# Feed-forward inputs share buffers with the first attention, and part of the feed-forward stage's head moves into that attention's last pass

## The chip, the cores and the metric

One core of one Trainium2 chip. The metric is device time in microseconds (us) of one execution, the median over several runs. Six actors matter: TensorE (PE, with its weight loads shown as PEld), VectorE (DVE), ScalarE (ACT), GpSimd (POOL), SyncE (SP), which issues nearly all transfers, and the DMA engines that carry them out. Each engine works through its own list of instructions in order; engines wait for each other on semaphores.

## The reference, cut to what matters

Two layers, each a gated attention and a gated feed-forward, on `x` of 16 x 64 rows of 512 numbers:

```python
x = x + tanh(g_xattn[0]) * L0_xattn(layernorm(x), ctx)   # 8 heads, window of 16 taps
x = x + tanh(g_ffn[0])   * L0_ffn(layernorm(x))          # dense + per-sample adapters
x = x + tanh(g_xattn[1]) * L1_xattn(layernorm(x), ctx, ctx, mask)  # 32 q heads, 8 kv heads
x = x + tanh(g_ffn[1])   * L1_ffn(layernorm(x))          # top-2 of 4 low-rank experts

def L0_ffn(x, gate, kernel, bias, lora_A, lora_B, lora_A_shared, lora_B_shared):
    A_eff = einsum('bn,nri->bri', gate, lora_A)          # 8 samples, 16 adapters, rank 32
    B_eff = einsum('bn,nor->bor', gate, lora_B)
    delta = B_eff @ (A_eff @ x) + lora_B_shared @ (lora_A_shared @ x)
    return x @ kernel + bias + delta
```

## The kernel before, in words

The rows of `x` stay in SBUF as eight tiles of 128 rows (`x_all`). The program has three stages, each a block in which every engine has its own list; between two stages all engines meet. Stage one is the first attention (`layer_0_attention`, L150), which also computes the rotated keys and the values of the second attention and stores them to DRAM. Stage two is the feed-forward (`layer_0_ffn`, L746). Stage three is the second attention with the experts (`layer_1_attention`, L1199).

Stage one makes eight passes p = 0 to 7 over the tiles: pass 0 and pass 7 are written out, 1 to 6 are a loop. Each pass has two halves h of the softmax over windows. The chain of a half: PE computes scores (`score`), DVE limits them, takes the maximum and subtracts it (`less_max`, L470 to L476), ACT makes the exp (L309), DVE sums and inverts (`normalise`, L482 and L485), POOL divides (`divide`, L427), PE turns the blocks (`turn`, L594), ACT copies them (`keep_turned`, L315), PE multiplies with the values (`attend`, L617), DVE gathers the heads (`gather`, L497 and L500), PE projects out (`project_out`, L573), ACT adds the bias (`out_evacuate`, L304), POOL adds to `x` (`x_update`, L420). Half 1 of the last pass runs behind the loop, alone.

The adapters' effective matrices are the gates times the adapters. DVE writes the gates as blocks (`mix_gates`, four operations on L717, into `mix`), in the last pass, between `less_max(7, 1)` and `normalise(7, 1)`. PE multiplies `lora_A` with `mix` in four parts k (`effective_a`, L728; eight instructions each), and ACT copies each part away (`keep_a`, L734); that lies in the tail of stage one, in the order effective_a(0), turn, effective_a(1), attend, effective_a(2) and (3), project_out. `lora_B` with `mix` (`effective_b`, L887) comes in two halves at the head of stage two, and ACT copies each half away in four pieces (L825) into `b_all`.

Stage two, for each tile p: DVE takes the first norm's moments (`norm1.moments_of`, L124 to L130), POOL the root (L138), DVE applies (L142); PE transposes (`transpose`, L895), ACT copies (`transposed`, L807), PE multiplies with `a_all` (L903) and `kernel` (L912) (together `base`), then through `middle` (ACT, L813 and L816) with `b_all` (`lora`, L927); DVE adds to `x`, takes the second norm, PE transposes again (`again`, L922), ACT and DVE split the result into a high and a low part. Beside that ACT and POOL split the first part of `wq` for stage three (`wq_high` L1190, `wq_low` L1195), in `wq_low` one quarter per tile, behind tiles 0 to 3. PE's list begins effective_b(0), transpose(0), effective_b(1), base(0), transpose(1), lora(0), base(1). SP issues at the stage's head the loads of `kernel` and `B_shared`, then those of stage three.

At the start of stage one SP issues `x`, the context, the first part of `wk`, the transposed context and `wv`; the gates and the adapters come later, behind the rest of `x` (L261 and `FfnInputs.load`).

## Time and profile before

| | us |
|---|---|
| median of 3 runs | 814.81 (814.69 to 814.95) |
| the profiled execution | 815.85 |
| its span, first to last instruction | 813.9 |
| PE busy / DVE / ACT / POOL | 753.5 / 563.7 / 356.0 / 320.5 |
| mean granted clock of TensorE | 0.979 |
| stage two's first matmul starts at | 242.84 |
| stage three's first matmul starts at | 309.64 |

The profile is of one execution. Its timeline lists instructions with start, duration and, in brackets, the idle time of the engine in front of them and what ended it; equal neighbours are merged, and "x8" says how many. The view of stretches gives each engine's busy time, the clock that TensorE was granted (1.00 is 2.4 GHz, 0.50 is 1.2 GHz) and the traffic. Durations of one line in different places can differ where engines get in each other's way. The numbers of lines are those of the kernel before.

### The profile page before, as it was taken

Reading aid. Unit: us, or ns where it says so; the run is one execution under the profiler, and the core shown is the slowest. Engines: PE = TensorE matmul, PEld = TensorE weight load, DVE = VectorE, ACT = ScalarE, POOL = GpSimd, SP = SyncE. Lnnn points to the kernel's source line nnn. Section 1 sums busy time; section 2 is a strip of 40 time slices with the busy share of each in tenths; the row PEclk is TensorE's granted clock in tenths of the full one; section 3 lists DMA queues with packets and bytes.
Section 4 is the critical chain, followed back from the end, with each engine's and each line's share of the span. In section 5 each row is a group of like instructions: output and inputs, shape, how many; then the busy total and the mean of one; then the engine's idle time right before and its main releaser. Section 6 shows DMA issues by size and latency. Waiting matters only on the chain.

```text
span 813.9 us, 16294 instructions
## 1 busy us (share of the span) xinstructions
PE 753.5 (93%) x6156; PEld 571.7 (70%) x6156; DVE 563.7 (69%) x916; ACT 356.0 (44%) x652; POOL 320.5 (39%) x251
## 2 busy tenths in 40 slices
PE   4899999999969998789999999899899999999996
PEld 2687778777854556667777777677677677677684
DVE  4788789788944755774874865864955946946866
ACT  6557575667524223352444244344333433433322
POOL 2745754466522313451441533424424423423012
PEclk8899999999999999899999999999999999999999
DMA  8432201220019010120310310310400300200002
GB/s 298 159 108 78 77 26 52 77 77 36 18 55 255 16 40 21 56 71 4 105 52 1 103 52 0 104 51 0 136 19 29 126 0 26 77 0 27 1 1 104
DMA packets 35410, 51.63 MB, mean 63 GB/s; under 512 B 5675, under 2 KB 17963, under 8 KB 35379
## 3 DMA queue, kind: packets, MB, share of 16 engines
q1 hardware_dynamic: 35235, 50.93, 19.4%
q8 instruction: 19, 0.31, 0.2%
q10 hardware_dynamic: 144, 0.29, 0.1%
q14 instruction: 12, 0.10, 0.0%
HBM read 40.73 MB, written 10.49 MB: 63 GB/s over the span
## 4 chain that ended last, share of the span: by engine, by line
PE 38%; DVE 14%; issue 5%; ACT 3%; POOL 1%; DVEq 0%; ACTq 0%; POOLq 0%
PE att_a_ps L87 31%; PE g_o_ps L1630 4%; DVE g_S L1459 3%; DVE g_smax L1467 2%; ACT g_qsw L1274 2%; DVE g_S L1469 2%; PE g_s_ps L1650 2%; DVE all_x_all L1494 1%; DVE g_qT L1442 1%; DVE g_ssum L1473 1%; PE g_m_ps L1129 1%; DVE g_S L1477 1%; POOL g_wol L1382 1%; DVE g_qcos L1430 1%; ACT g_oh L1299 1%
## 5 line engine op out<-in xcount | busy, mean ns | idle before, releaser
L1376 POOL TENSOR_TENSOR g_qsw<-g_qsw,att_sinq 128x512 f32<-128x512 f32 x64 | 82.5, 1293 | 210.6 <-ACT g_qsw L1274 210.6
L87 PE MATMUL att_a_ps<-att_xTh,att_wql 128*128 128x512 f32 x256 | 104.9, 410 | 14.6 <-DVE g_qcos L1430 10.1
L1274 ACT ACTIVATE g_qsw<-att_a_ps 64x512 f32<-64x512 f32 x128 | 75.9, 593 | 83.1 <-PE att_a_ps L87 65.1
L87 PE MATMUL att_a_ps<-att_xTl,att_wqh 128*128 128x512 f32 x256 | 100.2, 391 | 0.0
L87 PE MATMUL att_a_ps<-att_xTh,att_wqh 128*128 128x512 f32 x256 | 100.1, 391 | 0.0
L87 PE MATMUL att_a_ps<-g_woh,g_ol 128*128 128x512 f32 x224 | 89.9, 401 | 1.8 <-POOL g_wol L1382 1.8
L87 PE MATMUL att_a_ps<-g_wol,g_oh 128*128 128x512 f32 x224 | 89.1, 398 | 0.0
L87 PE MATMUL att_a_ps<-g_woh,g_oh 128*128 128x512 f32 x224 | 89.1, 398 | 0.0
L1430 DVE TENSOR_TENSOR g_qcos<-att_a_ps,att_cosq 128x512 f32<-128x512 f32 x64 | 44.1, 689 | 57.8 <-ACT g_qsw L1274 57.7
L1494 DVE SCALAR_TENSOR_TENSOR all_x_all<-att_a_ps,all_small,all_x_all 128x512 f32<-128x512 f32 x64 | 47.8, 747 | 49.6 <-PE att_a_ps L87 49.6
L1299 ACT ACTIVATE g_oh<-g_o_ps 128x512 fp32r<-128x512 f32 x56 | 30.4, 596 | 103.4 <-PE g_o_ps L1630 103.2
L87 PEld LDWEIGHTS att_a_ps<-att_xTh,att_wql 128*128 128x128 f32 x256 | 48.2, 188 | 32.1 <-DVE g_qcos L1430 13.6
L1442 DVE TENSOR_TENSOR g_qT<-g_qcos,g_qsw 128x512 f32<-128x512 f32 x64 | 58.0, 907 | 17.2 <-POOL g_qsw L1376 16.9
L1382 POOL TENSOR_TENSOR g_wol<-att_wo_land,g_woh 128x512 fp32r<-128x512 f32 x28 | 41.1, 1502 | 60.8 <-ACT g_woh L1280 60.8
L427 POOL TENSOR_TENSOR a_S<-a_S,a_srec 128x1504 f32<-128x1504 f32 x16 | 43.5, 2720 | 53.3 <-DVE a_srec L485 53.3
L1285 ACT ACTIVATE g_S<-g_S 128x512 f32<-128x512 f32 x32 | 20.2, 633 | 87.7 <-DVE g_S L1469 87.7
L87 PEld LDWEIGHTS att_a_ps<-att_xTh,att_wqh 128*128 128x128 f32 x256 | 48.2, 188 | 10.5
L87 PEld LDWEIGHTS att_a_ps<-att_xTl,att_wqh 128*128 128x128 f32 x256 | 48.3, 189 | 8.7 <-issue 0.2
L1488 DVE TENSOR_TENSOR g_ol<-g_o_ps,g_oh 128x512 fp32r<-128x512 f32 x56 | 36.1, 686 | 24.6 <-ACT g_oh L1299 24.6
L87 PEld LDWEIGHTS att_a_ps<-g_woh,g_ol 128*128 128x128 f32 x224 | 42.4, 189 | 12.4 <-POOL g_wol L1382 2.2
L87 PEld LDWEIGHTS att_a_ps<-g_woh,g_oh 128*128 128x128 f32 x224 | 42.5, 190 | 10.3
L87 PEld LDWEIGHTS att_a_ps<-g_wol,g_oh 128*128 128x128 f32 x224 | 42.5, 190 | 10.0
(187 smaller groups left out, 1629.4 us busy)
## 6 DMA issues: line engine op xcount, KB each, us to landing
att_wq_land<-in_wq SPq DMA_DIRECT2D x8, 1024.0 KB, 6.0
att_wo_land<-in_wo SPq DMA_DIRECT2D x8, 1024.0 KB, 5.2
k_scratch<-a_krot SPq DMA_DIRECT2D x8, 512.0 KB, 2.6
v_scratch<-a_vrow SPq DMA_DIRECT2D x8, 512.0 KB, 3.6
att_kT<-k_scratch SPq DMA_DIRECT2D x8, 512.0 KB, 3.7
att_vr<-v_scratch SPq DMA_DIRECT2D x8, 512.0 KB, 3.3
a_ctx_t<-in_ctx SPq DMA_DIRECT2D x8, 256.0 KB, 3.7
a_land<-in_wk SPq DMA_DIRECT2D x8, 256.0 KB, 3.9
```

The source lines that it names most:

```text
L87: last = pe.matmul(out, w, m, start=(k == 0 and n == 0), stop=(k == k_steps - 1 and n == 2))
L427: pool.tensor_tensor(taps, taps, rows, ALU.mult).then_inc(s["norm"], 1)
L1274: act.activation(qsw[h:h + 64, i % 2], bank("q", i, first)[64 - h:128 - h, :], ACT.Copy)\
L1299: act.activation(oh[:, :, :, b], o_ps[b][:], ACT.Copy).then_inc(s["ohi"], 2)
L1376: pool.tensor_tensor(t, t, sinq[:].rearrange("p (o q) -> p o q", o=1).broadcast_to([P, D // SEQ, SEQ]), ALU.mult).then_inc(s["qsin"], 1)
L1382: pool.tensor_tensor(low[:, h], wo_land[:, h], high[:, h].bitcast(F32), ALU.subtract)\
L1430: dve.tensor_tensor(qcos[:, i % 2].rearrange(per_seq, q=SEQ), bank("q", i, first)[:].rearrange(per_seq, q=SEQ), cosq[:].rearrange("p (o q) ...
L1442: dve.tensor_tensor(qT[:, half * 8:half * 8 + 8, h, :], qcos[:, i % 2].rearrange(per_seq, q=SEQ), qsw[:, i % 2].rearrange(per_seq, q=SEQ), ...
L1459: last = dve.tensor_tensor(S[:, 2 * c + t], s_ps[c % 2][:, t * 2 * P:(t + 1) * 2 * P].rearrange("p (h n) -> p h n", h=2), cap[:, 2 * c + t ...
L1488: dve.tensor_tensor(ol[:, :, :, b], o_ps[b][:], oh[:, :, :, b].bitcast(F32), ALU.subtract).then_inc(s["olo"], 2)
L1494: dve.scalar_tensor_tensor(x_all[:, t], bank("out", t)[:], gates[:, 1:2], x_all[:, t], ALU.mult, ALU.add).then_inc(s["x"], 1)
L1630: last = pe.matmul(o_ps[b][:, t % 2].rearrange("p h q -> p (h q)"), vr[r, t, :], PT[r, t, :], start=True, stop=True)
```

## The change

- Buffers: `kernel`, `b_all`, the first norm's output `xn` and its small tiles, and two banks of PSUM move from stage two into `FfnInputs`, which lives throughout. Stage one's score tile `S` is now a view of `b_all`, its rotation tiles `ksw` and `krot` of `kern`, its `xn` and `kv_ps` are shared; stage three's `qT`, `S`, `PT`, `qcos` and `qsw` are views of `lora`, `kern` and `b_all`. Shapes and accesses stay.
- Loads: gates and `eye_r` are issued at the start, ahead of `wv`, on a semaphore of their own. `kernel` is issued when the last rotated keys are stored, `B_shared` when the last blocks are turned.
- `mix_gates` moves from the last pass to the first, between `k_evacuate(1)` and `normalise(0, 1)`.
- PE's tail: effective_a(0), effective_a(1), turn, effective_a(2), attend, effective_a(3), project_out, effective_b(0). PE's head of stage two: transpose(0), effective_b(1), base(0), transpose(1), lora(0), base(1).
- ACT: the first copies out of effective_b follow transposed(0), the second half transposed(1); the high part of `wq` follows transposed(2).
- First norms: moments of tiles 0 and 1 and the application for tile 0 move to DVE's list between gather(7, 0) and gather(7, 1); their roots, and the copies of the shared A, to POOL's list between divide(7, 1) and x_update(7).
- `wq_low` follows tiles 1 to 4 in place of 0 to 3.

```diff
-        xn = al.sb("xn", [P, D])
+        xn = ffn.xn
-        S = al.sb("S", [P, 2, STRIPS, PER_HALF, PITCH])
+        S = ffn.b_all[:].rearrange("p (h g) (i k) -> p h g i k", g=STRIPS, k=PITCH)
-        ksw, krot = al.sb("ksw", [P, 2, D]), al.sb("krot", [P, 2, D])
+        ksw, krot = ffn.kern[:, 0:2], ffn.kern[:, 2:4]
-        kv_ps = [al.ps("kv_ps0", [P, D]), al.ps("kv_ps1", [P, D])]
+        kv_ps = ffn.eff_ps
...
             sp.dma_start(x_all[:, 1], x_view[:, 1]).then_inc(s["x1_in"], 16)
+            ffn.load_gates(sp, a)
             for k in range(KT):
...
             sp.wait_ge(s["k_st"], 16 * GROUPS)
+            ffn.load_kern(sp, a)
+            sp.wait_ge(s["pt"], 2 * PAIRS * BANKS)
+            ffn.load_b(sp, a)
             sp.wait_ge(s["v_st"], 16 * GROUPS)
...
             body(PAIRS - 1, more=False)
             row_evacuate(PAIRS - 1, 1)
             ffn.keep_a(act, eff_ps[0], 0)
+            ffn.keep_a(act, eff_ps[1], 1)
             keep_turned(PAIRS - 1, 1)
-            ffn.keep_a(act, eff_ps[1], 1)
             ffn.keep_a(act, eff_ps[0], 2)
             ffn.keep_a(act, eff_ps[1], 3)
             out_evacuate(PAIRS - 1, s_ps[:, 0])
...
             body(PAIRS - 1, more=False)
+            for p in range(2):
+                ffn.norm1.root(pool, p)
+                if p == 0:
+                    ffn.copy_shared(pool)
             x_update(PAIRS - 1)
...
                 less_max(p, 1)
                 if more:
                     k_evacuate(p + 1)
-                else:
+                if not before:
                     ffn.mix_gates(dve)
                 normalise(p, 1)
...
             body(PAIRS - 1, more=False)
             gather(PAIRS - 1, 0)
+            dve.wait_ge(s["x_add"], 2)
+            for p in range(2):
+                ffn.norm1.moments_of(dve, x_all[:, p], p)
+                if p == 0:
+                    dve.wait_ge(s["l0q"], PAIRS)
+                    ffn.norm1.apply(dve, ffn.xn[:], x_all[:, 0], 0)
             gather(PAIRS - 1, 1)
...
             body(PAIRS - 1, more=False)
             pe.wait_ge(s["v0_ev"], PAIRS)
             ffn.effective_a(pe, eff_ps[0], 0)
-            turn(PAIRS - 1, 1)
             pe.wait_ge(s["v1_ev"], PAIRS)
             ffn.effective_a(pe, eff_ps[1], 1)
+            turn(PAIRS - 1, 1)
+            ffn.effective_a(pe, eff_ps[0], 2)
             pe.wait_ge(s["att"], 2 * PAIRS - 1)
             turned(PAIRS - 1, 1, more=False)
             attend(PAIRS - 1, 1)
-            ffn.effective_a(pe, eff_ps[0], 2)
             ffn.effective_a(pe, eff_ps[1], 3)
             project_out(PAIRS - 1, s_ps[:, 0])
+            ffn.effective_b(pe, 0)
...
+        self.kern = al.sb("kern", [P, KT, D])
+        self.b_all = al.sb("b_all", [P, PAIRS, D])
+        self.xn = al.sb("xn", [P, D])
+        self.norm1 = RowNorm(al, "norm1")
+        self.eff_ps = [al.ps(f"eff_ps{h}", [P, D]) for h in range(2)]
...
     def mix_gates(self, dve):
-        dve.wait_ge(self.loaded, 16 * self.LOADS)
+        dve.wait_ge(self.gates_in, 32)
...
         if k == 0:
             pe.wait_ge(self.mixed, LORA_CHUNKS)
+            pe.wait_ge(self.loaded, 16 * self.LOADS)
         after(pe, self.a_ev, max(k - 1, 0))
...
+    def effective_b(self, pe, h):
+
+        pe.wait_ge(self.a_ev, KT - 1 + h)
+        for c in range(LORA_CHUNKS):
+            last = pe.matmul(self.eff_ps[h][:], self.mix[:, c, h * HALF:h * HALF + HALF].rearrange("p b r -> p (b r)"),
+                             self.lora_b[:, c], start=(c == 0), stop=(c == LORA_CHUNKS - 1))
+        last.then_inc(self.b, 1)
...
+    def keep_b(self, act, h):
+        act.wait_ge(self.b, h + 1)
+        for q in range(HALF):
+            act.activation(self.b_all[0:RANK, h * HALF + q], self.eff_ps[h][q * RANK:q * RANK + RANK], ACT.Copy)\
+               .then_inc(self.b_ev, 1)
...
+    def copy_shared(self, pool):
+        pool.wait_ge(self.loaded, 16 * self.LOADS)
+        for k in range(KT):
+            pool.tensor_copy(self.a_all[:, k, :, RANK:], self.a_shared[:, k].rearrange("p (o r) -> p o r", o=1)
+                             .broadcast_to([P, PAIRS, RANK])).then_inc(self.shared, 1)
...
+    def load_gates(self, sp, a):
+        sp.dma_start(self.gcol[:], a["gate"].rearrange("(c p) b -> p c b", p=P)).then_inc(self.gates_in, 16)
+        sp.dma_start(self.eye_r[:], a["eye_r"]).then_inc(self.gates_in, 16)
+
+    def load_kern(self, sp, a):
+        sp.dma_start(self.kern[:], a["kernel"].rearrange("(k p) o -> p k o", p=P)).then_inc(self.kern_in, 16)
+
+    def load_b(self, sp, a):
+        sp.dma_start(self.b_all[RANK:INNER], a["B_shared"].rearrange("r (o n) -> r o n", o=1)
+                     .broadcast_to([RANK + 1, PAIRS, D])).then_inc(self.b_in, 16)
...
     def load(self, sp, a):
-        for tensor, view in ((self.gcol[:], a["gate"].rearrange("(c p) b -> p c b", p=P)),
-                             (self.eye_r[:], a["eye_r"]),
-                             (self.lora_a, a["lora_A"].rearrange("(c p) i -> p c i", p=P)),
+        for tensor, view in ((self.lora_a, a["lora_A"].rearrange("(c p) i -> p c i", p=P)),
                              (self.lora_b, a["lora_B"].rearrange("(c p) o -> p c o", p=P)),
...
-        t2_ps = al.ps("t2_ps", [P, KT, P])
+        t2_ps = ffn.eff_ps[0][:].rearrange("p (k n) -> p k n", k=KT)
...
-            sp.dma_start(kern[:], a["kernel"].rearrange("(k p) o -> p k o", p=P)).then_inc(s["kern_in"], 16)
-            sp.dma_start(b_all[RANK:INNER], a["B_shared"].rearrange("r (o n) -> r o n", o=1)
-                         .broadcast_to([RANK + 1, PAIRS, D])).then_inc(s["b_in"], 16)
             att.load_first(sp, a)
...
-            norm1.start(pool)
             norm2.start(pool)
-            norm1.root(pool, 0)
-            norm1.root(pool, 1)
-            for k in range(KT):
-                pool.tensor_copy(a_all[:, k, :, RANK:], ffn.a_shared[:, k].rearrange("p (o r) -> p o r", o=1)
-                                 .broadcast_to([P, PAIRS, RANK])).then_inc(s["shared"], 1)
...
-            for p in range(KT):
+            for p in range(KT + 1):
                 tile(p)
-                att.wq_low(pool, 0, [p])
-            with pool.Fori(KT, PAIRS - 2) as p:
+                if p:
+                    att.wq_low(pool, 0, [p - 1])
+            with pool.Fori(KT + 1, PAIRS - 2) as p:
                 tile(p)
...
-            for h in range(2):
-                act.wait_ge(s["eff"], h + 1)
-                for q in range(HALF):
-                    act.activation(b_all[0:RANK, h * HALF + q], out_ps[q * RANK:q * RANK + RANK, h], ACT.Copy)\
-                       .then_inc(s["eff_ev"], 1)
-                if h == 0:
-                    transposed(0)
+                act.activation(xTh[:, :, ds(p * P, P)], t2_ps, ACT.Copy).then_inc(s["hi"], 1)
+
+            transposed(0)
+            ffn.keep_b(act, 0)
             middle(0)
             transposed(1)
+            ffn.keep_b(act, 1)
+            middle(1)
+            high(0)
+            transposed(2)
             att.wq_high(act, 0)
-            with act.Fori(1, PAIRS - 1) as p:
+            with act.Fori(2, PAIRS - 1) as p:
                 middle(p)
                 high(p - 1)
                 transposed(p + 1)
...
-            for p in range(2):
-                norm1.moments_of(dve, x_all[:, p], p)
-                apply1(p)
+            apply1(1)
             tile(0, before=False)
...
-            effective_b(0)
             transpose(0)
-            effective_b(1)
-            pe.wait_ge(s["eff_ev"], HALF)
-            pe.wait_ge(s["shared"], KT)
-            pe.wait_ge(s["kern_in"], 16)
+            ffn.effective_b(pe, 1)
+            pe.wait_ge(ffn.shared, KT)
+            pe.wait_ge(ffn.kern_in, 16)
             base(0)
             transpose(1)
             pe.wait_ge(s["ones"], 1)
-            pe.wait_ge(s["b_in"], 16)
+            pe.wait_ge(ffn.b_in, 16)
+            pe.wait_ge(ffn.b_ev, HALF)
             lora(0)
-            pe.wait_ge(s["eff_ev"], 2 * HALF)
             base(1)
             again(0)
             transpose(2)
+            pe.wait_ge(ffn.b_ev, 2 * HALF)
             lora(1)
...
-        self.a_ps = [al.ps("a_ps0", [P, D]), al.ps("a_ps1", [P, D])]
+        self.a_ps = [al.ps("a_ps0", [P, D]), bank]
...
-        qT = al.sb("qT", [P, BATCH, GH, SEQ])
-        qcos, qsw = al.sb("qcos", [P, 2, D]), al.sb("qsw", [P, 2, D])
-        S = al.sb("S", [P, PAIRS, 2, P])
+        qT = ffn.lora[:].rearrange("p c (b h q) -> p (c b) h q", h=GH, q=SEQ)
+        qcos, qsw = ffn.b_all[:, 4:6], ffn.b_all[:, 6:8]
+        S = ffn.kern[:].rearrange("p k (u h n) -> p (k u) h n", u=2, h=2)
         smax, ssum, srec = (al.sb(n, [P, PAIRS, 4]) for n in ("smax", "ssum", "srec"))
-        PT = al.sb("PT", [P, PAIRS, 2 * P])
+        PT = ffn.b_all[:, 0:4].rearrange("p a (t n) -> p (a t) n", t=2)
```

## Rows read from the trace of the kernel before

**Rows 1.** The page's first part: busy time, share of the span and instructions of each engine.

```profile
PE 753.5 (93%) x6156; PEld 571.7 (70%) x6156; DVE 563.7 (69%) x916; ACT 356.0 (44%) x652; POOL 320.5 (39%) x251
```

**Rows 2.** Timeline, tail of the first attention: start, us, engine, line, operation, count, [idle, releaser].

```profile
222.21 3.62 DVE L717 TENSOR_TENSOR ffn_mix<-ffn_gcol,ffn_eye_r 128x256 f32<-128x256 f32 x4
222.36 1.51 ACT L309 ACTIVATE a_S<-a_S 128x1504 f32<-128x1504 f32 x1
225.75 1.71 DVE L482 TENSOR_REDUCE a_ssum<-a_S 128x32 f32<-128x1504 f32 x1
225.97 1.97 PE L728 MATMUL a_kv_ps<-ffn_mix,ffn_lora 128*128 128x256 f32 x8 [0.65 <-DVE ffn_mix L717]
227.93 2.71 POOL L427 TENSOR_TENSOR a_S<-a_S,a_srec 128x1504 f32<-128x1504 f32 x1 [3.05 <-DVE a_srec L485]
230.69 1.97 PE L594 MATMUL a_s_ps<-all_small,a_S 128*128 128x128 f32 x16 [2.75 <-POOL a_S L427]
232.50 1.89 PE L728 MATMUL a_kv_ps<-ffn_mix,ffn_lora 128*128 128x256 f32 x8
234.32 1.16 PE L617 MATMUL a_o_ps<-a_PT,a_vT 47*32 47x128 f32 x64
236.05 1.52 DVE L500 SCALAR_TENSOR_TENSOR a_att<-a_o_ps,all_small,a_att 128x256 f32<-128x256 f32 x3
238.96 1.03 PE L573 MATMUL a_s_ps<-a_att,a_w_diag 128*128 128x256 f32 x4
240.88 1.26 POOL L420 TENSOR_TENSOR all_x_all<-all_x_all,a_otmp 128x512 f32<-128x512 f32 x1 [10.24 <-ACT a_otmp L304]
```

**Rows 3.** Stretches: length, busy us (instructions) by engine, granted clock, DMA share, GB/s.

```profile
240.00:242.80 2.80, 0.00 (x0) 0.00 (x0) 0.00 (x0) 0.78 (x1) 1.26 (x1) 1.00 0.00 0
244.00:246.00 2.00, 2.00 (x4) 0.81 (x3) 1.24 (x3) 0.00 (x0) 0.55 (x1) 0.50 0.68 214
...
362.00:367.00 5.00, 5.00 (x15) 3.97 (x16) 2.65 (x3) 0.11 (x1) 2.40 (x2) 0.66 0.65 210
393.00:413.00 20.00, 17.32 (x186) 13.88 (x185) 18.39 (x33) 8.52 (x17) 9.04 (x8) 1.00 0.37 114
```

**Rows 4.** Timeline, head of the feed-forward stage and its first tiles.

```profile
242.84 5.37 PE L887 MATMUL f_out_ps<-ffn_lora,ffn_mix 128*128 128x512 f32 x8 [2.85 <-PEq L152]
242.87 0.69 DVE L125 BATCH_NORM_STATS2 f_norm_stats<-all_x_all 128x6 f32<-128x512 f32 x1
244.71 0.55 DVE L142 TENSOR_SCALAR f_xn<-all_x_all,f_norm_moments,f_norm_rstd 128x512 f32<-128x512 f32 x1 [0.74 <-POOL f_norm_rstd L138]
246.47 0.55 POOL L138 TENSOR_TENSOR f_norm_rstd<-f_norm_moments,f_norm_power 128x1 f32<-128x1 f32 x1 [1.80 <-DVE f_norm_moments L130]
248.05 0.60 PE L895 MATMUL f_t_ps<-all_small,f_xn 128*128 128x128 f32 x4
248.49 3.60 PE L887 MATMUL f_out_ps<-ffn_lora,ffn_mix 128*128 128x512 f32 x8
252.12 2.43 ACT L825 ACTIVATE f_b_all<-f_out_ps 32x512 f32<-32x512 f32 x4 [0.82 <-PE f_out_ps L887]
257.92 2.18 ACT L1190 ACTIVATE att_wqh<-att_wq_land 128x512 fp32r<-128x512 f32 x4
258.12 1.07 PE L903 MATMUL f_ax_ps<-ffn_a_all,f_xnT 128*128 128x64 f32 x8
...
267.85 1.41 DVE L142 TENSOR_SCALAR f_xn<-all_x_all,f_norm_moments,f_norm_rstd 128x512 f32 x1 [0.73 <-POOL f_norm_rstd L138]
```

**Rows 5.** Start: one stretch, two of the timeline, L717's shortest/median/longest in ns.

```profile
18.00:20.00 2.00, 2.00 (x5) 1.59 (x6) 1.97 (x2) 2.00 (x4) 0.07 (x1) 0.50 0.03 9
21.65 1.05 ACT L375 ACTIVATE a_wvh<-a_PT 128x1024 fp32r<-128x1024 f32 x1
42.74 1.72 DVE L482 TENSOR_REDUCE a_ssum<-a_S 128x32 f32<-128x1504 f32 x1 [3.26 <-ACT a_S L309]
L717 DVE TENSOR_TENSOR ffn_mix<-ffn_gcol,ffn_eye_r x4: 411/958/1523, 222.2 to 225.4; 128x256 f32<-128x256 f32 x4
```

40 lines of the change are left out of this document (17 added, 23 removed).

## Prediction, made before the changed kernel was run

> **What bounds the kernel now.** I read the page first: TensorE (PE) is busy 93% of the span [rows 1], so what a change is worth is what it takes from PE's idle time or gives back of PE's clock, at the place where it acts. The chain that ended last goes back only to the second attention, so for the seam between first attention and feed-forward I read the timeline there, and then the stretches with PE's granted clock. The reader should see three things in [rows 2]. After attend(7,0) PE stands until DVE has made `mix` (L717, 3.62 us in all), and DVE's sum for the last softmax (L482) stands behind that same `mix`: exp on ACT ended at 222.36+1.51 = 223.87, the sum began at 225.75. Then PE stands 2.75 us until POOL has divided and the last turn can start (230.69). Last, from the end of project_out (238.96+1.03 = 239.99) until 242.84 [rows 4] PE does nothing: ACT adds the bias, POOL adds to x (ends 240.88+1.26 = 242.14), all engines meet, and 0.70 us later the next stage starts. That stage begins at a granted clock of 0.50, the lower of the two levels (1.2 of 2.4 GHz), where it had been 1.00 in the idle stretch in front [rows 3]: effective_b(0) takes 5.37 us, effective_b(1), the same eight matmuls, 3.60 us [rows 4]. From there to the end of the stage PE has no gap worth a term, so whatever brings base(1) forward brings the end forward.
>
> **The change part by part.** Times are those of the profiled execution.
>
> *Mix gates leaves the last pass.* The sum can start with exp's end, 223.9 instead of 225.75. From sum to divide is 2.18 us (225.75 to 227.93), the divide takes 2.71: it ends at 223.9+2.2+2.7 = 228.8 instead of 230.64. PE no longer waits for `mix` either: effective_a(0) starts behind attend(7,0), which ends at 225.97-0.65 = 225.32.
>
> *Order of the tail on PE.* effective_a(1) goes ahead of the turn. At 1.9 us each (1.97 and 1.89 in the rows), effective_a(0) and (1) run from 225.3 to 229.1, over the divide; so PE and no longer POOL sets the turn, at 229.1 instead of 230.69. The turn's end is 231.1. effective_a(2) takes the place beside ACT's copies of the turned blocks that effective_a(1) had, so attend(7,1) starts at 229.1 + (234.32-230.69 = 3.63) = 232.7 and ends at 233.9. effective_a(3) follows, to 235.8. DVE's gather behind attend ends at 236.05+1.52 = 237.57 now, 2.09 after attend's end at 235.48; so at 236.0 after the change. project_out therefore waits for DVE, about 0.2, and runs 236.0 to 237.0, where it was 238.96 to 239.99 behind two effective_a's. All of this rests on [rows 2].
>
> *effective_b(0) moves ahead of the meeting of engines.* It runs while ACT and POOL finish the last tile (bias, add: 240.88+1.26-239.99 = 2.15 us). At the full clock it costs 3.60: PE ends at 240.6, POOL at 239.2. So PE is the last to arrive; I keep the 0.70 us and start the new stage at 241.3 instead of 242.84. This part alone loses part of what the tail gained, since it makes the tail longer; it pays in the stage behind.
>
> *The stage's head.* What stays of it is transpose(0), effective_b(1), base(0), transpose(1), lora(0): from 248.05 to base(1) at 258.12 is 10.07 us, all at the full clock [rows 4]. So base(1) starts at 241.3+10.1 = 251.4: 6.7 us earlier. Does the clock stay up? The stretch before the fall had 2.85 us without a matmul; after the change the longest gap between 225.3 and the stage's start is the meeting itself, 0.7. I take the fall as gone. Of the 6.7 us, 5.37-3.60 = 1.77 is the clock, the rest idle time of PE.
>
> *Loads.* kernel and B_shared were issued by SP at the stage's head; now kernel is issued behind the last k store and B_shared behind the last turn (231.1), so there are over 15 us for each until base(0) and lora(0) read them. On SP, B_shared's wait holds back only the wait for the v store and the next stage's loads, which stand behind the meeting anyway. Cost nothing; the cover is those 15 us.
>
> *First norms.* Moments, root and apply of tile 0 and moments and root of tile 1 took from 242.87 to 246.47+0.55 = 247.0, 4.2 us [rows 4], DVE and POOL in turn. In the new place they begin when gather(7,0) is done, about 228.0 (1.8 earlier than now), and root(0) is queued behind the divide (228.8): DVE is through at about 232.2, with 1.7 us to spare before gather(7,1) at 233.9, which is queued behind them on DVE. On POOL the add to x is queued behind root(1) and the copies of the shared A; they end by 234, the add is due at 238. Cost nothing; if the cover goes, gather and all behind it are late one to one. In the old place they lay beside effective_b(0), so no gain either.
>
> *keep_b(1) on ACT* now lies between transposed(1) and middle(1), where the splitting of wq lay: 2.43 against 2.18 [rows 4]. Ends 0 and 0.25; I take 0.1, since PE has half of base(1)'s matmuls to do before it needs that copy.
>
> *Splitting of wq moves one tile later.* Where POOL makes the low part of wq, DVE's second norm took 1.41 us [rows 4]; without POOL beside it the same operation takes 0.55 (L142 at 244.71). Four tiles carry it before and after, but the first had more room than the fifth will have. Ends 0 and 0.9; I take 0.2.
>
> *mix gates in the first pass.* It lies behind k_evacuate(1), where DVE is idle for 3.26 us until exp ends at 42.74 [rows 5]. Four operations cost between 4 x 0.411 = 1.6 us (hidden, 0) and 4 x 1.523 = 6.1 us (2.8 too long), as the shortest and longest were. POOL is busy in that stretch as it was at the old place, so I take the old sum, 3.62: 0.4 too long, of which PE sees perhaps 0.3. On the short and long operations: the row shows 411 ns and 1523 ns for the same work, the long ones beside POOL. The Trainium skill ("SBUF — State Buffer", section "SBUF: two separate sides") says that a DVE operation with two SBUF inputs and GpSimd take a shared port pair in turn for whole instructions, the loser blocked. The four would then alternate with POOL's operations there, and an estimate by that page puts each at the wait for a whole POOL operation, so the cost nearer to the upper end than to 0.3; the row's median of 958 ns, 3.8 us for four, speaks for less.
>
> *Gate loads at the start.* Two small loads are now issued by SP ahead of wv. All loads of the start are over by 18 us (DMA share 0.03 from there), and ACT reads the last part of wv at 21.65 with no idle time in front [rows 5]. A delay of up to 3.6 us is covered; beyond that it counts one to one. I take 0. The Trainium skill ("DMA: Bandwidth & Descriptors", its opening table) wants 512 bytes or more for line rate, less being read, modified and written; the gates are rows of 32 bytes. By it these loads are slow for their size; no row shows their price alone, and only if they cost more than 3.6 us would the sum move.
>
> *Memory.* The tiles that now share buffers keep their shapes and their engines' access; the rows show no operation whose time would depend on the address. Bound: 0.
>
> **Sum.** 6.7 - 0.1 - 0.2 - 0.3 = 6.1 us. The span goes from 813.9 to 807.8, the profiled execution from 815.85 to 809.75. The median of the runs, 814.81, lies 1.04 below that execution; the same step gives 808.7.
>
> **The rivals.**
> *The clock still falls at the seam*, or a new fall comes in its place: 1.77 lost, 810.5. For it: the tail is still thin in matmuls beside the loops. Against: PE's longest gap falls from 2.85 to 0.7. Chance 0.09.
> *One fall less behind the seam.* The second attention has falls of its own (0.66 in the mean from 362 to 367 [rows 3]), and everything there shifts by 6 us; each is worth about as much, 1.8: 806.9. Chance 0.10.
> *A wait takes the place of the one removed*: norms late on DVE, so gather(7,1) late, or `mix` in the first pass at its upper end. Each 1 to 2.8 us: 809.7 to 811.5. For it: DVE, POOL and DVE again stand in a chain with 1.7 us to spare. Chance 0.12; a third of it above 811.
> *The change does not do what it says*: PE does the same work, and if the last turn were bound by something that the profile does not name, only the clock would come back: 813.0. Chance 0.04.
> *Slower.* The second attention's groups each begin with PE waiting on DVE's softmax: of 20 us PE is busy 17.3, at a clock of 1.00 [rows 3], and six groups of the loop look alike. If the shift made the clock fall there in each of the six, at 1.77 each, that is 10.6 us: 819.3. It decides from four falls on (7.1 against 6.1). Against: the six stand at different distances from the start and none fell. Chance 0.03.
>
> **How the numbers follow.** The forecast, 807.8 to 809.7, has 0.62. The likeliest time is 808.7. The low end takes in all small costs at 0 and one fall less: 808.7-0.6-1.8 = 806.3. The high end takes `mix` at its upper end (2.5 more): 811.2. That leaves out the top of the third rival, the fourth and the slower one, 0.11 and a little of the forecast. A measurement of this kernel can tell about 0.2%, 1.6 us, from no change. Faster by more: forecast, the first three rivals, part of the fourth, 0.94; within: 0.03; slower: 0.03.
>
> **What would show it.** Right: DVE's last sum directly behind exp; the last turn about 1.6 earlier; project_out near 236; effective_b(0) at 3.6 us and no granted clock below 1.00 between 240 and 260; base(1) near 251.4; the first full pass of the loop no later than before by more than 0.4. Wrong: DVE's gather(7,1) waiting for its own engine; PE waiting in base(0) on a load or on ACT; DVE's sum in the first pass later by over 1 us; a new stretch at 0.50 in the second attention.

## The result and the profile after

The changed kernel took 806.38 us (median of four: 809.58, 806.10, 806.65, 805.35) beside 814.88 for the kernel before: a ratio of 0.988, 95% interval 0.984 to 0.992. Two more comparisons (e1 and e9) gave 0.991 (0.9885 to 0.9932) and 0.991 (0.9878 to 0.9933). The forecast of 808.7, a ratio of 0.9925, lies just above the first of these intervals and just inside the other two. The time was 2.3 us below the forecast, at the very low end of its range (806.3). By the ratio it lies below the range, whose low end is 0.9896 of the 814.81 of before.

Now the profile after. The page's first part shows PE as busy as before [rows 1]:

```profile
PE 753.6 (93%) x6156; PEld 572.5 (71%) x6156; DVE 564.4 (70%) x916; ACT 355.3 (44%) x652; POOL 320.5 (40%) x251
```

The tail of the attention and the head of the feed-forward stage, in the timeline of the profiled execution after (start, us, engine, line, operation, count, idle and releaser), answer to [rows 2, 4]:

```profile
223.05 1.50 ACT L313 ACTIVATE ffn_b_all<-ffn_b_all 128x1504 f32<-128x1504 f32 x1
224.59 1.72 DVE L491 TENSOR_REDUCE a_ssum<-ffn_b_all 128x32 f32<-128x1504 f32 x1 [1.63 <-ACT ffn_b_all L313]
224.87 1.16 PE L632 MATMUL a_o_ps<-a_PT,a_vT 47*32 47x128 f32 x64
225.96 3.72 PE L751 MATMUL ffn_eff_ps<-ffn_mix,ffn_lora 128*128 128x256 f32 x16
226.77 2.71 POOL L432 TENSOR_TENSOR ffn_b_all<-ffn_b_all,a_srec 128x1504 f32<-128x1504 f32 x1 [1.41 <-DVE a_srec L494]
229.54 1.97 PE L609 MATMUL a_s_ps<-all_small,ffn_b_all 128*128 128x128 f32 x16
233.17 1.16 PE L632 MATMUL a_o_ps<-a_PT,a_vT 47*32 47x128 f32 x64
236.48 1.13 PE L588 MATMUL a_s_ps<-a_att,a_w_diag 128*128 128x256 f32 x4 [0.23 <-DVE a_att L509]
237.44 3.60 PE L759 MATMUL ffn_eff_ps<-ffn_lora,ffn_mix 128*128 128x512 f32 x8
241.37 0.63 PE L926 MATMUL f_t_ps<-all_small,ffn_xn 128*128 128x128 f32 x4 [0.33 <-PEq L152]
241.83 3.60 PE L759 MATMUL ffn_eff_ps<-ffn_lora,ffn_mix 128*128 128x512 f32 x8
245.27 1.00 PE L934 MATMUL f_ax_ps<-ffn_a_all,f_xnT 128*128 128x64 f32 x8
...
251.01 1.09 PE L934 MATMUL f_ax_ps<-ffn_a_all,f_xnT 128*128 128x64 f32 x8
```

The reader should see five steps of the prediction. DVE's sum (224.59) stands directly behind exp. effective_a(0) and (1), sixteen matmuls at L751, run over POOL's divide, and the turn follows them without a gap. project_out waits 0.23 us for DVE. effective_b(0) takes 3.60 us, not 5.37, and ends 0.33 us before the next stage. base(1), the last line, starts at 251.01. The forecast's 251.4 looks close only because attend(7,0) came 0.7 us later in this execution than in the profile of before (224.87, 224.17).

The stretches of the same execution (length, busy us and instructions by engine, granted clock, DMA share, GB/s) show where the clock is up and where a new fall lies, at the start of the second attention (302.67 after). The last line is the same place in the kernel before, where that stage starts at 309.64:

```profile
250.00:260.00 10.00, 10.00 (x44) 5.64 (x43) 6.64 (x21) 6.60 (x14) 1.10 (x3) 1.00 0.53 194
303.00:308.00 5.00, 5.00 (x13) 3.84 (x13) 1.82 (x3) 0.83 (x2) 1.29 (x1) 0.50 0.31 82
```

```profile
310.00:315.00 5.00, 5.00 (x24) 4.12 (x23) 2.89 (x5) 1.99 (x4) 2.36 (x2) 1.00 0.36 85
```

The seam is clean, but at the start of the second attention the clock fell where it had not before. So the span, 807.8, is only 6.1 us shorter than the 813.9 of before, although base(1) comes 7.1 us earlier, while the other three executions after were 3.1 to 4.5 us shorter than the profiled one. That the profiled execution's span is the forecast's 807.8 to the tenth is luck: the seam gave more than forecast, and the new fall took some of it back. That raised the question: how much is the seam, and how much are clock falls that come and go?

Every execution enters the seam at a different time, so I count from the start of attend(7,0), the 64 matmuls at L632 (L617 before), to base(1):

| profile | attend(7,0) | stage starts | base(1) | attend to base(1) |
|---|---|---|---|---|
| before | 224.17 | 242.84 | 258.12 | 33.95 |
| before again (e2) | 224.85 | 243.50 | 258.77 | 33.92 |
| after | 224.87 | 241.37 | 251.01 | 26.14 |
| after again (e1) | 224.04 | 240.53 | 250.17 | 26.13 |
| after, third (e9) | 224.50 | 241.00 | 250.63 | 26.13 |

The seam gives 7.8 us in each pair. It had been forecast to give 6.7.

### The profile page after: what moved, and what is told of

Its sections match the earlier page's. It is cut to its first block, busy times and chain, and to the rows that moved or that the text cites. A ratio compares the mean times of both kernels' runs of the same rounds, so it can differ in the third digit from the quotient of the medians.

```text
span 807.8 us, 16284 instructions
## 1 busy us (share of the span) xinstructions
PE 753.6 (93%) x6156; PEld 572.5 (71%) x6156; DVE 564.4 (70%) x916; ACT 355.3 (44%) x652; POOL 320.5 (40%) x251
## 4 chain that ended last, share of the span: by engine, by line
PE 38%; DVE 14%; issue 5%; ACT 3%; POOL 1%; DVEq 0%; ACTq 0%; POOLq 0%
PE ffn_eff_ps L87 15%; PE att_a_ps L87 15%; PE g_o_ps L1661 4%; DVE ffn_kern L1490 3%; DVE g_smax L1498 2%; ACT ffn_b_all L1305 2%; DVE ffn_kern L1500 2%; PE g_s_ps L1681 2%; DVE ffn_lora L1473 2%; DVE all_x_all L1525 1%; DVE g_ssum L1504 1%; DVE ffn_kern L1508 1%; PE g_m_ps L1159 1%; DVE ffn_b_all L1461 1%; POOL g_wol L1413 1%
## 5 line engine op out<-in xcount | busy, mean ns | idle before, releaser
L1407 POOL TENSOR_TENSOR ffn_b_all<-ffn_b_all,att_sinq 128x512 f32<-128x512 f32 x64 | 82.3, 1291 | 212.1 <-ACT ffn_b_all L1305 212.1
L1473 DVE TENSOR_TENSOR ffn_lora<-ffn_b_all 128x512 f32<-128x512 f32 x64 | 58.1, 908 | 17.1 <-POOL ffn_b_all L1407 16.8
L87 PE MATMUL att_a_ps<-att_xTh,att_wql 128*128 128x512 f32 x128 | 52.1, 407 | 11.9 <-DVE ffn_b_all L1461 9.5
L87 PE MATMUL ffn_eff_ps<-att_xTh,att_wql 128*128 128x512 f32 x128 | 53.8, 420 | 2.6 <-PEq L799 1.7
L87 PE MATMUL ffn_eff_ps<-att_xTh,att_wqh 128*128 128x512 f32 x128 | 51.0, 399 | 0.0
L87 PE MATMUL ffn_eff_ps<-att_xTl,att_wqh 128*128 128x512 f32 x128 | 51.0, 398 | 0.0
L87 PE MATMUL att_a_ps<-att_xTl,att_wqh 128*128 128x512 f32 x128 | 50.2, 392 | 0.0
L87 PE MATMUL att_a_ps<-att_xTh,att_wqh 128*128 128x512 f32 x128 | 50.1, 391 | 0.0
L87 PE MATMUL att_a_ps<-g_woh,g_ol 128*128 128x512 f32 x112 | 45.0, 402 | 0.6 <-DVE ffn_b_all L1461 0.6
L87 PE MATMUL att_a_ps<-g_woh,g_oh 128*128 128x512 f32 x112 | 44.3, 395 | 0.0
```

Source lines behind the costliest of these rows:

```text
L87: last = pe.matmul(out, w, m, start=(k == 0 and n == 0), stop=(k == k_steps - 1 and n == 2))
L1407: pool.tensor_tensor(t, t, sinq[:].rearrange("p (o q) -> p o q", o=1).broadcast_to([P, D // SEQ, SEQ]), ALU.mult).then_inc(s["qsin"], 1)
L1473: dve.tensor_tensor(qT[:, half * 8:half * 8 + 8, h, :], qcos[:, i % 2].rearrange(per_seq, q=SEQ), qsw[:, i % 2].rearrange(per_seq, q=SEQ), ...
```

## The experiments

Theory A: the seam is a sum of parts that each show in the rows, 7 to 8 us, and the rest is falls of the clock elsewhere that differ from execution to execution. Its rivals B, C and D and the narrower theories E and F are told in the expectations. Times are medians; the ratio is to the kernel before on the same chip.

**e1, e2: both kernels again.** No edit.

> The changed kernel again, unaltered, for how its executions scatter. Theory A (the seam gives 7 to 8 us, and the rest of the result is stretches of half clock that come and go elsewhere, each worth 1.7 to 3.4 us): the times spread over about 3 us, the mean granted clock of an execution goes with its time, and the profiled execution has its half-clock stretches in other places than the first profile (that had 29 to 35.6, 302 to 308.6, 332.9 to 336.9, 796.9 to 800.3). Rival B (the seam alone gives all of 8.5 us): the times agree within 1 us near 806.2, and no stretch moves. Both expect about 0.989 of the time before.

> The kernel before again, unaltered, beside the others of this chip. Both theories expect 814.8 us and a ratio of 1.000. Theory A expects some spread of times here too, smaller than in the changed kernel if the runs so far (814.69 to 814.95) are typical; rival B expects none. It also sets how large a difference this comparison can tell from nothing.

e1: 807.96 us, 805.6 to 811.2 over six executions, ratio 0.991 (0.9885 to 0.9932). e2: 816.78 us, 814.6 to 818.3, ratio 1.000 (0.998 to 1.001). The scatter is wider than A said (5.6 us for about 3), and wider in the kernel before than expected: over the chips of these experiments it ran from 812.3 to 823.0 (73 executions, median 816.7), so the 814.7 to 815.0 of the three runs shown were a lucky narrow sample. The half-clock stretches of e1 lie at 13.8 to 23.6, 30.8 to 34 and 327 to 335; those at 302 and 797 are gone. B falls. But A's other claim fails here: in e1 the mean granted clock of an execution does not go with its time (both 805.6 and 811.2 had 0.986). Some falls cost nothing, as e11 shows.

**e3: mix alone.** The kernel before with this part only:

```diff
             sp.dma_start(x_all[:, 1], x_view[:, 1]).then_inc(s["x1_in"], 16)
+            ffn.load_gates(sp, a)
...
-                else:
+                if not before:
                     ffn.mix_gates(dve)
```

> The kernel before with one part of the change alone: the gate loads at the start and mix gates in the first pass. Theory A, by the steps of the prediction: DVE's last sum directly behind exp (about 224 instead of 225.75), the last divide and so the last turn 1.8 us earlier (about 228.9), the stage behind it 1.8 us earlier, minus up to 0.3 for mix in the first pass: 813.0 to 813.3. Rival C (part of what the change gained beyond the forecast comes from mix being cheaper in its new place and from loads at the start): 812.5 or less. Rival D (gate loads at the start or mix in the first pass cost what the last pass gains): 814.5 or more, with the score matmuls of the start or DVE's first sum later by over 1 us.

813.80 us, ratio 0.996 (0.995 to 0.998). The stage starts 16.81 us behind attend(7,0) instead of 18.67: the 1.8 of the prediction. The whole gain was 2.9 us by the ratio, with 1.2 of uncertainty either way, so C is not excluded by the time; the rows of the first pass, below, speak against it, since mix costs there rather than gains. They also show D's sign, a later sum, but the time is not D's.

```profile
240.57 6.67 PE L892 MATMUL f_out_ps<-ffn_lora,ffn_mix 128*128 128x512 f32 x8 [2.85 <-PEq L152]
257.14 1.08 PE L908 MATMUL f_ax_ps<-ffn_a_all,f_xnT 128*128 128x64 f32 x8
```

base(1), the second line, is only 0.57 us nearer to attend(7,0) (223.76) than before, 33.38 for 33.95, because in this execution effective_b(0) ran at half clock to its end: 6.67 us for 5.37. So the old seam is not the same in every execution, and the 7.8 us hold for the two profiles of the kernel before, both with 5.37.

**e4: effective_b(0) back at the stage's head.**

```diff
             project_out(PAIRS - 1, s_ps[:, 0])
-            ffn.effective_b(pe, 0)
...
+            ffn.effective_b(pe, 0)
             transpose(0)
```

> The changed kernel with effective_b(0) put back at the head of the feed-forward stage, ahead of transpose(0). Theory A: the stage starts about 0.7 us earlier, then effective_b(0) stands in its head: 3.6 us if the clock stays up (2.9 slower than the changed kernel, about 809.3), 5.4 us with the clock at half again, as in the kernel before (4.6 slower, about 811). The clock falls if an idle stretch of over 2 us at the seam is what brings it down. Rival B (moving effective_b(0) was worth little, the gain is in the tail): under 1.5 slower.

810.24 us, ratio 0.993 (0.991 to 0.995). In the timeline the idle stretch and the fall are back:

```profile
239.66 5.37 PE L758 MATMUL ffn_eff_ps<-ffn_lora,ffn_mix 128*128 128x512 f32 x8 [2.50 <-PEq L152]
...
254.47 1.09 PE L933 MATMUL f_ax_ps<-ffn_a_all,f_xnT 128*128 128x64 f32 x8
```

attend(7,0) was at 224.42, so attend to base(1) is 30.05 us, 3.91 more than after; 1.77 of it is the clock (5.37 for 3.60), the other 2.14 the cover behind ACT's bias and POOL's add, which the forecast had put at 2.15. This run's own rival, under 1.5, falls in the rows. Only this execution was profiled. Of the six, three with a mean granted clock of 0.981 to 0.983 took 811.0 to 812.2 us, and three with 0.986 to 0.992 took 809.0 to 809.5, near the 811 and 809.3 expected with and without the fall; so the fall may not come every time.

**e5: the old order of the tail.** On ACT the copies move back with it.

```diff
             ffn.effective_a(pe, eff_ps[0], 0)
+            turn(PAIRS - 1, 1)
             ffn.effective_a(pe, eff_ps[1], 1)
-            turn(PAIRS - 1, 1)
-            ffn.effective_a(pe, eff_ps[0], 2)
...
             attend(PAIRS - 1, 1)
+            ffn.effective_a(pe, eff_ps[0], 2)
             ffn.effective_a(pe, eff_ps[1], 3)
```

> The changed kernel with the old order of the tail on TensorE and ACT: the last turn ahead of effective_a(1), effective_a(2) and (3) together ahead of project_out. Theory A (the seam's gain is a sum of parts that each show in the rows: about 1.9 from mix, 1.6 from this order, 3.9 from effective_b(0), 0.4 from the head): the time from attend(7,0) to project_out grows from 11.61 to about 12.9, the stage starts 1.3 later, the kernel is 1.3 to 1.6 slower than the changed one. Rival (the order is worth nothing, since POOL's divide sets the turn anyway): project_out within 0.3 of where it was, same time.

809.55 us, ratio 0.991 (0.988 to 0.994). attend(7,0) at 224.01:

```profile
228.68 1.97 PE L609 MATMUL a_s_ps<-all_small,ffn_b_all 128*128 128x128 f32 x16 [1.59 <-POOL ffn_b_all L432]
...
236.96 1.03 PE L588 MATMUL a_s_ps<-a_att,a_w_diag 128*128 128x256 f32 x4
...
241.74 0.63 PE L926 MATMUL f_t_ps<-all_small,ffn_xn 128*128 128x128 f32 x4 [0.33 <-PEq L152]
```

project_out comes 12.95 us behind attend(7,0) instead of 11.61, the stage 1.23 later than after. PE waits 1.59 us for the divide, which effective_a(1) covers in the changed order. The time, within its interval, cannot tell 1.3 us; the rows do, and the rival (within 0.3) falls.

**e6: TensorE kept busy ahead of the old stage.** The kernel before, with nine matmuls of 128x512 into a bank that nobody reads then (keep_busy issues the given number of them):

```diff
             project_out(PAIRS - 1, s_ps[:, 0])
+            keep_busy(pe, s_ps[:, 1], ctxTh, 9)
```

> The kernel before with nine matmuls of 128x512 added on TensorE behind project_out, about 2.1 us of work in the 2.85 us in which TensorE stood idle ahead of the feed-forward stage; nobody reads what they write. Theory A (the idle stretch is what brings the clock down in the stage's head): no granted clock below 1.00 between 240 and 260, effective_b(0) at 3.60 instead of 5.37, the kernel 1.77 faster than before, about 0.9978. Rival (the clock falls for another reason, and in the changed kernel it only happened not to): effective_b(0) stays at 5.37 or more, same time or slower.

815.46 us, ratio 0.998 (0.996 to 1.000).

```profile
228.90 3.27 PE L600 MATMUL a_s_ps<-all_small,a_S 128*128 128x128 f32 x16 [2.75 <-POOL a_S L433]
...
239.51 2.43 PE L94 MATMUL a_s_ps<-a_ctxTh 128*128 128x512 f32 x9
242.75 3.67 PE L894 MATMUL f_out_ps<-ffn_lora,ffn_mix 128*128 128x512 f32 x8 [0.81 <-PEq L158]
```

The head has its full clock: idle 0.81 us instead of 2.85, effective_b(0) at 3.67. Yet attend to base(1) is 33.94 us, as before, because in this execution the clock fell at the other idle stretch, in front of the turn (3.27 us for 1.97, and 2.30 for 1.89 behind it). That fall came some 10 us ahead of the added matmuls (239.51), so they cannot have brought it. With the same idle 2.75 us the turn kept its clock in before and in e2. So e6 alone does not show that the added matmuls held the clock up in the head: an execution that had its fall earlier may have had none there anyway, and the rival is not excluded. e4 and e7 speak for A, since each puts an idle stretch back into the changed kernel and has the fall again. The change removed both stretches (2.75 and 2.85).

Over all profiles the rows at the stage's head agree: with 2.50 to 2.85 us of idle ahead of its first matmuls the clock fell in five of five (before, e2, e3, e4, e7), with 0.33 to 0.81 in none of nine (after, e1, e5, e6, e8 to e12). At the turn they do not: with 2.75 it fell in one of three (e6, not before and e2).

**e7: first norms back at the stage's head.** moments, root and apply, and the copies of the shared A, moved out of the tail into the next stage.

```diff
             gather(PAIRS - 1, 0)
-            dve.wait_ge(s["x_add"], 2)
-            for p in range(2):
-                ffn.norm1.moments_of(dve, x_all[:, p], p)
...
+            norm1.moments_of(dve, x_all[:, 0], 0)
+            apply1(0)
+            norm1.moments_of(dve, x_all[:, 1], 1)
             apply1(1)
```

> The changed kernel with the first norms (and the copies of the shared A on POOL) back at the head of the feed-forward stage. The prediction priced moving them at nothing because in the kernel before they lay beside effective_b(0). Theory A: without effective_b(0) in that place the first transpose waits for them, 2.4 us by the rows of before (from 242.84 to the end of the first apply at 245.26): about 2.4 slower than the changed kernel if the clock holds, up to 4.2 with the clock at half for the two effective_b. It also tells whether the meeting of the engines is 0.33 (as in the changed kernel) or 0.70 (as before) with these operations out of the tail. Rival (the norms are hidden wherever they stand): same time.

811.31 us, ratio 0.993 (0.991 to 0.996).

```profile
242.88 1.12 PE L922 MATMUL f_t_ps<-all_small,ffn_xn 128*128 128x128 f32 x4 [2.79 <-DVE ffn_xn L142]
243.79 4.73 PE L749 MATMUL ffn_eff_ps<-ffn_lora,ffn_mix 128*128 128x512 f32 x8
```

attend(7,0) was at 223.91 and base(1) at 254.10: 30.19 us, 4.06 more than after, the upper end: 2.46 is idle time (2.79 for 0.33), the other 1.6 the clock. The move that the prediction priced at nothing is the one without which moving effective_b(0) gives nothing back: e4, with the norms moved and effective_b(0) not, has 30.05.

**e8: TensorE kept busy in the changed kernel, first try.**

```diff
+                    keep_busy(pe, o_ps[:, 0], ctxTh, 8)
                     pe.wait_ge(s["wv_lo_a"], KT // 2)
...
+            keep_busy(pe, t1_ps[:].rearrange("p k n -> p (k n)"), xTh, 3)
             again(PAIRS - 1)
+            keep_busy(pe, t1_ps[:].rearrange("p k n -> p (k n)"), xTh, 5)
...
                         pe.wait_ge(s["qrot"], QT * g + GH * (1 + c // 2))
+                    if c == 2 and not late(g):
+                        keep_busy(pe, o_ps[0][:].rearrange("p t h q -> p (t h q)"), xTh, 18)
```

> The changed kernel with matmuls added where TensorE stands idle ahead of a stretch at half clock: eight in the first pass ahead of the wait for the low part of wv, eight at the end of the feed-forward stage, eighteen in the first group of the second attention ahead of its wait for the first softmax; nobody reads what they write. Theory A (idle stretches bring the clock down, and each fall costs TensorE 1.6 to 3 us where it bounds): no granted clock below 1.00 at 29 to 35, 302 to 308 and 332 to 337, 2 to 4 us faster than the changed kernel, about 0.986 of before. Rival (the added matmuls delay as much as the clock gives back, or the falls only move): within 1 us of the changed kernel, or slower.

811.96 us, ratio 0.994 (0.992 to 0.996): no faster than the changed kernel. It looks slower beside the 0.991 of e1 and e9, but those are other chips and the intervals overlap. The profiled execution has a mean granted clock of 0.997 and took 809.9 us; of the twelve, the six at 0.993 or more took 809.1 to 811.7, the six at 0.987 or less 812.3 to 813.0. The eighteen stood behind the wait instead of in it, ran at half clock, and pushed the scores back:

```profile
329.52 5.88 PE L94 MATMUL g_o_ps<-att_xTh 128*128 128x512 f32 x18 [4.23 <-DVE ffn_lora L1482]
335.32 2.09 PE L1662 MATMUL g_s_ps<-att_kT,ffn_lora 128*64 128x64 f32 x64
```

**e9 to e11: mix moved to the very start, and TensorE kept busy, second try.** In the profiles so far, mix in the first pass took 3.8 to 4.95 us. e3 and e6 have falls in the same places of the start (14 to 21, none at 28 to 35), and differ there in mix and its two loads alone. First e6, which has mix late, then e3:

```profile
40.59 1.72 DVE L488 TENSOR_REDUCE a_ssum<-a_S 128x32 f32<-128x1504 f32 x1 [2.41 <-ACT a_S L315]
53.58 2.00 PE L589 MATMUL a_s_ps<-a_kpad,a_qx 32*128 32x47 f32 x64
```

```profile
38.08 4.95 DVE L719 TENSOR_TENSOR ffn_mix<-ffn_gcol,ffn_eye_r 128x256 f32<-128x256 f32 x4
38.42 1.48 POOL L412 TENSOR_TENSOR a_ksw<-a_ksw,all_small 128x512 f32<-128x512 f32 x1
39.97 1.35 POOL L416 TENSOR_TENSOR a_krot<-a_krot,a_ksw 128x512 f32<-128x512 f32 x1
41.29 1.45 POOL L407 TENSOR_TENSOR a_wl<-a_land,a_wh 128x512 fp32r<-128x512 f32 x1
42.95 1.71 DVE L483 TENSOR_REDUCE a_ssum<-a_S 128x32 f32<-128x1504 f32 x1
54.94 2.00 PE L584 MATMUL a_s_ps<-a_kpad,a_qx 32*128 32x47 f32 x64
```

The three lines of POOL show it busy beside mix. The sum is 2.36 us later, and PE's fourth score 1.36. Where the clock falls at 28 to 35, exp itself comes later, and the same mix is almost hidden: the sum at 43.81 after, at 43.39 in e2. Theory E says that this price depends on the fall. e10 gives the loads to ACT's queue and puts mix where DVE and POOL are idle:

```diff
-            ffn.load_gates(sp, a)
...
             act.dma_start(small[:], a["small"]).then_inc(s["small_in"], 16)
+            ffn.load_gates(act, a)
...
-                if not before:
-                    ffn.mix_gates(dve)
...
+            ffn.mix_gates(dve)
             dve.wait_ge(s["zeroed"], 3)
             k_evacuate(0)
```

e11 is e10 with the matmuls of e8, fifteen instead of eighteen in the second attention and now ahead of its wait.

> The changed kernel, unaltered, beside the next three on one chip. Both theories expect about 0.990 of the time before (0.9882 and 0.9909 so far), with attend(7,0) to base(1) at 26.1 us as in the two profiles so far (33.9 in the kernel before).

> The changed kernel with mix gates moved once more: its two small loads are issued by ACT behind its own first load, and DVE makes mix at the very start, where it stands 3.7 us idle between its first norm (7.1) and the first evacuation of k (10.8), with POOL almost idle beside it. Theory E (the price of mix in the first pass depends on TensorE's clock: where the clock falls there at 28 to 35, DVE waits for exp anyway and mix is hidden; where it does not, DVE sets the pace and mix costs 1.4 us, 54.94 against 53.58 for the fourth score of the runs with early and late mix): mix takes 1.7 to 2.5 us at the start and delays nothing, attend(7,0) lies near 222.4 in a run without a fall at 28 to 35 and near 224.2 in one with it; 0 to 1.4 us faster than the changed kernel by run, 0.5 to 1 in the median. Rival (mix is hidden in both places, the differences at attend(7,0) are from the start): same time, attend(7,0) between 223.8 and 224.9.

> The last kernel with matmuls added that nobody reads, to keep TensorE busy: eight in the first pass ahead of the wait for the low part of wv, eight at the end of the feed-forward stage, fifteen in the first group of the second attention, this time ahead of its wait for the rotated q, so that they lie in the idle stretch and not behind it (eighteen behind it cost 4.3 us). Theory E: no granted clock below 1.00 at 28 to 35, 302 to 308 and 327 to 338; attend(7,0) near 222.4, the second scores of that group 2.08 instead of 3.68; 3 to 5 us faster than the changed kernel, near 0.984 of before. Rival (the falls only move to the next idle stretch, as one did in the kernel before with nine matmuls added): within 1.5 us of the changed kernel.

e9 808.64 us, ratio 0.991 (0.988 to 0.993); e10 807.02, 0.990 (0.987 to 0.9925); e11 806.58, 0.988 (0.986 to 0.991). The mix of e10, as one group in the view of its tile (shortest, median and longest in ns), then its first pass:

```profile
L738 DVE TENSOR_TENSOR ffn_mix<-ffn_gcol,ffn_eye_r x4: 411/416/1486, 7.0 to 9.1; 128x256 f32<-128x256 f32 x4
```

```profile
40.63 1.72 DVE L491 TENSOR_REDUCE a_ssum<-ffn_b_all 128x32 f32<-128x1504 f32 x1 [2.41 <-ACT ffn_b_all L313]
...
53.57 2.00 PE L597 MATMUL a_s_ps<-a_kpad,a_qx 32*128 32x47 f32 x64
```

The half of E that this execution can test holds: without a fall at 28 to 35, sum and score stand where e6 had them, and attend(7,0) at 222.40, as the 222.4 expected. The other half, 224.2 with a fall, was not profiled. The median is 1.6 us below e9's, more than the 0.5 to 1 expected, but the two scatter over each other. e11, and last the same two rows of scores in e1:

```profile
321.91 2.08 PE L1661 MATMUL g_s_ps<-att_kT,ffn_lora 128*64 128x64 f32 x64
323.92 3.69 PE L94 MATMUL g_o_ps<-att_xTh 128*128 128x512 f32 x15
329.03 2.09 PE L1661 MATMUL g_s_ps<-att_kT,ffn_lora 128*64 128x64 f32 x64 [1.42 <-DVE ffn_kern L1498]
332.31 0.50 PE L87 MATMUL att_a_ps<-att_xTh,att_wql 128*128 128x512 f32 x1 [1.19 <-POOL att_wql L1233]
339.34 0.50 PE L87 MATMUL att_a_ps<-att_xTh,att_wql 128*128 128x512 f32 x1 [0.83 <-DVE ffn_b_all L1469]
386.46 2.09 PE L1661 MATMUL g_s_ps<-att_kT,ffn_lora 128*64 128x64 f32 x64 [0.79 <-DVE ffn_kern L1498]
```

```profile
329.72 3.68 PE L1651 MATMUL g_s_ps<-att_kT,ffn_lora 128*64 128x64 f32 x64 [4.98 <-DVE ffn_kern L1490]
387.15 2.08 PE L1651 MATMUL g_s_ps<-att_kT,ffn_lora 128*64 128x64 f32 x64 [0.79 <-DVE ffn_kern L1490]
```

None of the three falls is there, and the scores take 2.09 us instead of the 3.68 of e1. Two of the three (28 to 35 and 302 to 308) were missing in e10 too, without added matmuls, so only the third can be put down to them. And from these scores to those of the next group it is 57.43 us (329.03 to 386.46), exactly as in e1 with its fall (329.72 to 387.15): in e11 PE waits 1.19 us for POOL and 0.83 for DVE where e1 waits for neither. Other engines set the pace there, and the clock is worth nothing. attend(7,0) came at 222.99, not near 222.4: the eight added matmuls of the first pass put the fourth score at 54.15 instead of 53.57. So e11 gained 2.1 us in the median on e9, not the 3 to 5 expected, and its executions lie closer together (805.6 to 807.3, e9 806.7 to 810.1). It is the best kernel of the study on its chip; the lead over e10, 0.4 us, is no more than chance.

**e12: keep_b(1) ahead of middle(0) again on ACT.**

```diff
             ffn.keep_b(act, 0)
+            ffn.keep_b(act, 1)
             middle(0)
             transposed(1)
-            ffn.keep_b(act, 1)
```

> The changed kernel with one edit undone: keep_b(1) on ACT again directly behind keep_b(0), ahead of middle(0), as in the kernel before. The prediction charged 0.1 us for moving it; the rows after show the head 0.43 shorter from transpose(0) to base(1). Theory F (in the old place its 2.4 us hold back ACT's copy of ax, for which the third quarter of base(0) waits): base(0) to base(1) 6.2 instead of 5.74, ACT's copy of ax at the end of keep_b(1), the kernel 0.4 slower than the changed one, too little for the times to show. Rival (the head is shorter for the earlier norms or loads): base(0) to base(1) stays at 5.74.

808.92 us, ratio 0.991 (0.988 to 0.994).

```profile
244.28 1.00 PE L934 MATMUL f_ax_ps<-ffn_a_all,f_xnT 128*128 128x64 f32 x8
244.48 2.43 ACT L766 ACTIVATE ffn_b_all<-ffn_eff_ps 32x512 f32<-32x512 f32 x4 [0.53 <-PE ffn_eff_ps L759]
...
246.93 0.22 ACT L854 ACTIVATE f_ax<-f_ax_ps 128x64 f32<-128x64 f32 x1
247.21 1.13 PE L943 MATMUL f_out_ps<-ffn_kern,f_xnT 128*128 128x512 f32 x2 [0.16 <-ACT f_ax L854]
```

F holds: ACT's copy of ax stands behind keep_b(1), PE waits for it, and base(0) to base(1) (at 250.44) is 6.16 us instead of 5.74; attend to base(1) is 26.56, 0.42 more than after. The time, as expected, does not show it.

## Why the prediction came out 2.3 us high

*The seam, 6.7 forecast, 7.8 measured.* Right in mechanism, part by part: mix 1.86 at the stage's start (e3; forecast 1.8 at the sum); order of the tail 1.23 (e5); effective_b(0) 3.91 (e4), its clock 1.77 of it as forecast. With the 0.42 of e12 and the 0.37 of the meeting, both below, the parts make 7.79, so next to nothing of the seam is left over. project_out came 11.61 behind attend(7,0); the forecast's 236.0 is 11.8. Two terms were mis-sized:

- *The meeting of engines.* I kept the 0.70 us between the last engine's end and the next stage; it measured 0.33 after and in e1, e5 and e8 to e12, and 0.35 even in e4, where POOL was last as before. That is 0.37. What shortened it is not settled. In e7, with the norms back at the head, it is 0.28 from PE's end to POOL's first operation, and 0.29 after; but PE arrives last in both. No run has POOL last in the changed kernel without the moved norms, so they are not excluded.
- *The head, 10.07 carried over, 9.64 measured.* I copied the old duration and then charged 0.1 for moving keep_b(1). The old row already held a wait on ACT's copy of ax behind keep_b(1), 0.16 as the profile shows it and 0.43 from start to start. The move removed it. The step "Ends 0 and 0.25; I take 0.1" excluded a gain without a reason; e12 gives it, 0.42.

These make 0.8 of the 1.1; the rest, 0.3, is the tail: project_out 0.2 earlier than forecast, and effective_b(0) starting 0.96 behind it, not 1.0.

*Small costs, 0.6 forecast.* The splitting of wq: base(1) to the second attention's first matmul is 51.66 us after (251.01 to 302.67) and 51.52 before: 0.14 for the 0.2 and the 0.1 together. mix in the first pass: 0.02 to 0.25 where the clock falls at 28 to 35 (after against e2, e4 against before, by attend(7,0)), 1.4 where it does not (e3 against e6). For the shorter fall at 30 to 35 that e1, e5, e7, e9 and e12 have, no run without mix gives the price. The forecast named the whole range, 0 to 2.8, but made the price of DVE's own row; what decides, as far as these two pairs show, is whether PE or DVE sets the pace of that pass, and that changes from execution to execution.

On that same term the Trainium skill ("SBUF — State Buffer", section "SBUF: two separate sides") spoke for the upper end, since an operation of DVE with two SBUF inputs and one of GpSimd that reads SBUF exclude each other. The trace agrees more than my choice did: 1.5 us for the longer ones beside POOL (median 1500 ns in e3), 0.41 for most where POOL is idle (e10), the four together 4.7 to 4.95 in most profiles and not 3.6.

*Priced at nothing, and right:* loads, gates and memory. The gate loads land 7.8 to 8.1 us after issue (after, e1, e9), and the passes behind the seam repeat to 0.1 us: from the second group's second scores to the same matmuls of the experts' router (390.48 to 790.99 after) 400.5 us after and in e1, 400.6 in e2. No stretch at half clock appeared in the six groups, the slower rival. The norms kept their place: gather(7,1) is not late.

*What the sum did not hold.* It took the falls elsewhere as fixed. They move: of the falls in before, those at 363 and 759 are missing after, and those at 302 and 797 are new. At 302 PE sets the pace, and the fall costs 1.6 us (e9) to 2.5 (after) from base(1) to the second scores of the second attention's first group, 81.1 and 82.0 us against 79.6 in e1. The rival "one fall less" priced each at 1.8, the loss at the seam; elsewhere a fall cost less. The one at 358 to 367 (before, e4, e7) cost 0.7 us between the second scores of the first two groups (58.1 us, against 57.4 to 57.5 without it). The one at 748 to 763 (before, e3, e7, e10) cost about 0.6 on the way from there to the experts' router matmuls (401.0 to 401.2, against 400.5 to 400.6). Falls come and go in both kernels. Two of the signs named for "wrong" did appear: a new stretch at 0.50 in the second attention, and, by e3 against e6, the sum of the first pass later by over 1 us.

Seam less small costs is 7.8 - 0.14 - (0 to 1.4), 6.3 to 7.7 us; the two comparisons with more executions give 7.4 to 7.7 by their ratios. The 8.5 of the first is larger by what an execution scatters. So of the 2.3 us missed, 1.1 is the seam. The small costs came out between 0.5 below the forecast 0.6 and 0.9 above it, by the execution, and the rest is scatter that no run here assigns to one cause.

## What to carry to other kernels

Measure a seam from an event just ahead of it: there the profiles agreed to 0.03 us, while whole executions scattered by several. When a row's duration is carried over into a new order, ask first which wait is already in it; an operation moved off a queue can shorten what you copied. A transfer of work into "idle" time of an engine holds only while another engine sets the pace there; look for a place where nobody waits, as the very start was for mix.
